# Diagonal LSTM over 16 images in two chains: one chain runs 13 steps ahead beside the second half's statistics, then the other takes two steps to its one

### Which function is being tuned?

```python
x = x + conv(group_norm(x), w_is, b_is, w_ss, b_ss)     # x: [16, 128, 64, 64], 32 groups of 4 channels
# conv: row i is shifted right by i, so that step t takes the pixels of one anti-diagonal (127 steps)
i_s = einsum('oi,bihw->bohw', w_is, skew(x)) + b_is
def step((h, c), ist):
    h_shift = h moved down by one row
    gates = ist + w_ss[:, :, 0] @ h_shift + w_ss[:, :, 1] @ h + b_ss
    o, f, i = sigmoid(gates[:, :3 * C]);  g = tanh(gates[:, 3 * C:])
    c = f * c + i * g
    h = o * tanh(c)
    return (h, c), h
# the group norm's mean and variance are over 4 channels and all 64 x 64 pixels of an image
```

### Which lines change?

- Five images' statistics (4, 8, 10, 12 and 14) are made on ScalarE: a sum by quarters (`Identity` with `accum_out`), then the sum of squares about the image's mean (`Square`, the same), 8 pieces of 1024 columns an image. VectorE keeps eleven images.
- Chain 0 makes steps 0 to 12 before chain 1 starts (LEAD 13). In these units VectorE has 32 chunks of `bn_stats` (four images) and ScalarE 32 pieces (four images), spread evenly. Then come (0, t0), (1, t), (1, t + 1) for t0 = 13 to 24, until chain 1 is one step behind, and from there the units alternate as before.
- A block is normalised in three shares (two if it has at most 16 rows), where it was two (one); the first instruction of a share moves between the cell and the hidden state of the unit, the rest of it stands behind the low part of the share before.
- A fourth stage buffer lies in chain 1's first two input buffers, and chain 1's blocks go through its three buffers in another order. Blocks 0 and 1 of chain 0 are stored between the image loads.

```diff
--- before.py
+++ after.py
@@ -18,10 +18,14 @@
 SUB = 512
 PIECES = 4
 NARROW = 16
-STAGES = 3
+STAGES = 4
 XBUF = 3
 HBUF = 2
-LEAD = 1
+LEAD = 13
+STORED_EARLY = {11: 0, 13: 1}
+CLOSE = 1
+WAIT = 0
+SCALAR_STATS = (4, 8, 10, 12, 14)
 SLOT = 128
 
...
 def plan_units():
 
-    units = [(0, t) for t in range(LEAD)]
-    for t in range(STEPS - LEAD):
-        units += [(0, t + LEAD), (1, t)]
-    return units + [(1, t) for t in range(STEPS - LEAD, STEPS)]
+    units, t = [(0, t) for t in range(LEAD)], 0
+    for t0 in range(LEAD, STEPS):
+        units.append((0, t0))
+        for _ in range(2 if t0 - t > CLOSE and t0 >= LEAD + WAIT else 1):
+            units.append((1, t))
+            t += 1
+    return units + [(1, t1) for t1 in range(t, STEPS)]
 
 
 UNITS = plan_units()
@@ -95,9 +102,18 @@
     LARGE.append(LARGE[-1] + (not small(_t)))
 
 
+VECTOR_STATS = [m for m in range(NB) if m not in SCALAR_STATS]
+
+
+def narrow(k):
+    return BLOCKS[k][3] <= NARROW
+
+
 def shares(k):
 
-    return 1 if k == 0 or BLOCKS[k][3] <= NARROW else 2
+    if k == 0:
+        return 1
+    return 2 if narrow(k) else 3
 
 
 def shares_to(k):
@@ -108,13 +124,19 @@
 
     if k + 1 == NBLK or i >= shares(k + 1):
         return None
-    each = B // shares(k + 1)
-    return i, i * each, each
+    bounds = [-(-B * part // shares(k + 1)) for part in range(shares(k + 1) + 1)]
+    return i, bounds[i], bounds[i + 1] - bounds[i]
+
+
+def one_add(k):
+
+    t0, n, _, _ = BLOCKS[k]
+    return small(t0) and small(t0 + n - 1)
 
 
 def adds_to(k):
 
-    return sum(1 if small(t0 + n - 1) else n for t0, n, _, _ in BLOCKS[:k + 1])
+    return sum(1 if one_add(j) else BLOCKS[j][1] for j in range(k + 1))
 
 
 def diagonal_lstm_program(nc, x, x_diag, w_all, b_is, b_ss, ident16, group_mean, out_diag):
...
-        stage = sb("stage", [P, STAGES, H * W], F32)
+        stage = sb("stage", [P, STAGES - 1, H * W], F32)
...
-        h_out = sb("h_out", [P, CH, B * (H + 1)], F32)
+        h_out = sb("h_out", [P, CH, Q * SLOT + B], F32)
...
+        def image_ap(m, start, size):
+
+            j = m % STAGES
+            whole = stage[:, j] if j < STAGES - 1 else x_raw[:, 1, 0:2].rearrange("p k n -> p (k n)")
+            return whole[:, start:start + size]
+
+        def x_buffer(c, k):
+
+            return (k + 2 * c) % XBUF
+
...
             def load_image(m):
                 if m >= STAGES:
-                    sp.wait_ge(s_stage_read, CHUNKS * (m - STAGES + 1))
+                    sp.wait_ge(s_stage_read[m % STAGES], CHUNKS * (m // STAGES))
                 for part in range(PIECES):
                     cols = slice(part * (H * W // PIECES), (part + 1) * (H * W // PIECES))
-                    sp.dma_start(stage[:, m % STAGES, cols], x[m, :, cols]).then_inc(s_stage[m % STAGES][part], 16)
+                    sp.dma_start(image_ap(m, cols.start, H * W // PIECES), x[m, :, cols]).then_inc(s_stage[m % STAGES][part], 16)
 
             def load(c, k):
                 n = OFFSET[k + 1] - OFFSET[k]
-                j = k % XBUF
+                j = x_buffer(c, k)
+                if c == 1 and j < 2 and k < XBUF:
+                    sp.wait_ge(s_stage_read[STAGES - 1], CHUNKS * (NB // STAGES))
                 if k >= XBUF:
                     sp.wait_ge(s_store[c][j], 16 * (k // XBUF))
                 sp.dma_start(x_raw[:, c, j, 0:n], x_diag[c, :, OFFSET[k]:OFFSET[k + 1]]).then_inc(s_x[c][j], 16)
...
             for m in range(B, NB):
                 load_image(m)
+                if m in STORED_EARLY:
+                    store(0, STORED_EARLY[m])
+                    load(0, STORED_EARLY[m] + XBUF)
             for k in range(XBUF):
                 load(1, k)
             for c, t in UNITS:
                 k, i = place(t)
-                if i + 1 == BLOCKS[k][1]:
+                if i + 1 == BLOCKS[k][1] and not (c == 0 and k in STORED_EARLY.values()):
                     store(c, k)
                     if k + XBUF < NBLK:
                         load(c, k + XBUF)
...
-            def image_stats(m):
-                if m >= 2:
-                    dve.wait_ge(s_moments, m - 1)
-                for part in range(CHUNKS):
-                    if part % (CHUNKS // PIECES) == 0:
-                        dve.wait_ge(s_stage[m % STAGES][part // (CHUNKS // PIECES)], 16 * (m // STAGES + 1))
-                    nc.vector.bn_stats(stats[:, m % 2, part, :],
-                                       stage[:, m % STAGES, part * SUB:(part + 1) * SUB]).then_inc(s_stage_read, 1)
-                dve.wait_ge(s_stage_read, CHUNKS * (m + 1))
-                nc.vector.bn_aggr(moments[:, m, :],
-                                  stats[:, m % 2].rearrange("p n k -> p (n k)")).then_inc(s_moments, 1)
+            def chunk_stats(n):
+
+                turn, part = divmod(n, CHUNKS)
+                m = VECTOR_STATS[turn]
+                read = s_stage_read[m % STAGES]
+                if part == 0 and turn >= 2:
+                    dve.wait_ge(s_moments, turn - 1)
+                if part % (CHUNKS // PIECES) == 0:
+                    dve.wait_ge(s_stage[m % STAGES][part // (CHUNKS // PIECES)], 16 * (m // STAGES + 1))
+                nc.vector.bn_stats(stats[:, turn % 2, part, :],
+                                   image_ap(m, part * SUB, SUB)).then_inc(read, 1)
+                if part + 1 == CHUNKS:
+                    dve.wait_ge(read, CHUNKS * (m // STAGES + 1))
+                    nc.vector.bn_aggr(moments[:, m, :],
+                                      stats[:, turn % 2].rearrange("p n k -> p (n k)")).then_inc(s_moments, 1)
 
...
-            def normalise(c, k, first, count):
-                src = block_ap(x_raw[:, c, k % XBUF], k)
-                dst = block_ap(x_norm[:, c], k)
+            def images_of(c, k, first, count):
+                return (block_ap(buf, k)[:, :, :, first:first + count] for buf in (x_raw[:, c, x_buffer(c, k)], x_norm[:, c]))
+
+            def each(c, k, v, first, count):
+
                 _, steps, _, rows = BLOCKS[k]
-                dve.wait_ge(s_x[c][k % XBUF], 16 * (k // XBUF + 1))
-                if rows <= NARROW:
-                    src, dst = (v[:, :, :, first:first + count] for v in (src, dst))
-                    m = slice(c * B + first, c * B + first + count)
-                    each = lambda v: v[:, m].unsqueeze(1).unsqueeze(1).to_broadcast([P, steps, rows, count])
-                    nc.vector.tensor_tensor(dst, src, each(mean), ALU.subtract).then_inc(s_centred[c], 1)
+                v = v[:, c * B + first:c * B + first + count]
+                return v.unsqueeze(1).unsqueeze(1).to_broadcast([P, steps, rows, count])
+
+            def normalise_first(c, k, part, first, count):
+
+                dve.wait_ge(s_x[c][x_buffer(c, k)], 16 * (k // XBUF + 1))
+                if narrow(k):
+                    src, dst = images_of(c, k, first, count)
+                    nc.vector.tensor_tensor(dst, src, each(c, k, mean, first, count), ALU.subtract).then_inc(
+                        s_centred[c], 1)
                     centred[c] += 1
+                else:
+                    normalise_image(c, k, first)
+
+            def normalise_rest(c, k, part, first, count):
+                if narrow(k):
+                    _, dst = images_of(c, k, first, count)
                     dve.wait_ge(s_centred[c], centred[c])
-                    nc.vector.tensor_tensor(dst, dst, each(rstd), ALU.mult).then_inc(s_norm[c], 1)
+                    nc.vector.tensor_tensor(dst, dst, each(c, k, rstd, first, count), ALU.mult).then_inc(s_norm[c], 1)
                     return
-                for b in range(first, first + count):
-                    m = c * B + b
-                    last = nc.vector.tensor_scalar(dst[:, :, :, b], src[:, :, :, b], mean[:, m:m + 1],
-                                                   rstd[:, m:m + 1], ALU.subtract, ALU.mult)
+                for b in range(first + 1, first + count):
+                    last = normalise_image(c, k, b)
                 last.then_inc(s_norm[c], 1)
+
+            def normalise_image(c, k, b):
+                src, dst = images_of(c, k, b, 1)
+                m = c * B + b
+                return nc.vector.tensor_scalar(dst, src, mean[:, m:m + 1], rstd[:, m:m + 1], ALU.subtract, ALU.mult)
 
...
             def start(c):
                 group_stats(c)
-                normalise(c, 0, 0, B)
+                normalise_first(c, 0, 0, 0, B)
+                normalise_rest(c, 0, 0, 0, B)
                 split_low(c, 0, 0, 0, B)
 
             for n, by in enumerate((2.0 ** 14, 2.0 ** 3, 2.0 ** -8, 0.0)):
                 nc.vector.memset(ones[32 * n:32 * n + 32, :], by)
-            image_stats(0)
+            early = CHUNKS * sum(m < B for m in VECTOR_STATS)
+            late = CHUNKS * len(VECTOR_STATS) - early
+            for n in range(CHUNKS):
+                chunk_stats(n)
             weight_scales()
             split_bias()
-            for m in range(1, B):
```

(96 more changed lines are left out.)

### What does the profiler show before the change?

The page is one execution under the profiler, slowest core; times in us unless marked ns, Lnnn a source line. Parts: engine busy times, 40 slices in busy tenths (PEclk is TensorE's granted clock), DMA queues, the critical chain, the costliest instruction groups (busy, mean ns, idle before and its releaser), DMA issues.

```text
span 1198.1 us, 22839 instructions
## 1 busy us (share of the span) xinstructions
PE 1049.5 (88%) x9380; PEld 728.3 (61%) x9380; DVE 987.9 (82%) x2375; ACT 644.5 (54%) x1266; POOL 13.4 (1%) x13
## 2 busy tenths in 40 slices
PE   1003778899999999999999999999999999999886
PEld 0003767888776665555444444555566678898886
DVE  8797888888888888878787778787877888888886
ACT  2001456666665656555554555555566666666654
POOL 3000000000000000000000000000000000000000
PEclk9555999999999999999999999999999999999998
DMA  9982121222212221211111111112111112111110
GB/s 368 408 315 99 54 77 59 67 75 85 90 54 75 87 88 61 100 66 66 66 66 67 66 64 64 60 60 91 57 65 73 56 49 76 67 58 50 53 43 29
DMA packets 28472, 107.14 MB, mean 89 GB/s; under 512 B 4048, under 2 KB 6736, under 8 KB 27344
## 3 DMA queue, kind: packets, MB, share of 16 engines
q1 hardware_dynamic: 28368, 105.69, 24.3%
HBM read 70.06 MB, written 35.62 MB: 88 GB/s over the span
## 4 chain that ended last, share of the span: by engine, by line
PE 59%; DVE 29%; issue 6%; ACT 4%; DMA 1%; SPq 0%; POOLq 0%; POOL 0%; DVEq 0%
PE gate L596 26%; PE gate L582 19%; PE gate L602 7%; PE gate L600 7%; DVE fio L383 4%; DVE x_norm L350 4%; ACT cell_g L487 4%; DVE cell_g L385 4%; DVE h_hi L398 3%; DVE h_lo L405 3%; DVE stats L283 3%; DVE h_out L403 2%; DVE x_lo L357 2%; DVE x_raw L423 2%; DMA bias_in<-in_b_ss 1%
## 5 line engine op out<-in xcount | busy, mean ns | idle before, releaser
L596 PE MATMUL gate<-h_hi,w_t 128*128 128x24 f16 (+31 forms) x4032 | 556.0, 275 | 45.3 <-DVE h_hi L398 25.6
L478 ACT ACTIVATE fio<-gate,bias,down 128x160 f32<-128x160 f32 (+29 forms) x576 | 333.9, 613 | 209.0 <-PE gate L602 207.8
L596 PEld LDWEIGHTS gate<-h_hi,w_t 128*128 128x128 f16 x4032 | 321.0, 98 | 194.7 <-DVE h_hi L398 34.7
L582 PE MATMUL gate<-x_hi,w_t 128*128 128x16 f16 (+32 forms) x2032 | 353.4, 274 | 0.0
L582 PE MATMUL gate<-x_lo,w_t 128*128 128x16 f16 (+32 forms) x1016 | 265.4, 274 | 0.0
L600 PE MATMUL gate<-h_lo,w_t 128*128 128x24 f16 (+31 forms) x1008 | 247.9, 275 | 0.0
L602 PE MATMUL gate<-h_lo,w_t 128*128 128x24 f16 (+31 forms) x1008 | 247.5, 275 | 0.0
L383 DVE TENSOR_TENSOR fio<-fio,cell_g 128x32 f32<-128x32 f32 (+32 forms) x254 | 175.7, 692 | 58.7 <-ACT cell_g L478 53.3
L582 PEld LDWEIGHTS gate<-x_hi,w_t 128*128 128x128 f16 x2032 | 177.6, 98 | 66.9
L487 ACT ACTIVATE cell_g<-cell_g 128x16 f32<-128x16 f32 (+32 forms) x254 | 106.3, 418 | 202.5 <-DVE cell_g L385 201.3
L398 DVE TENSOR_TENSOR h_hi<-fio,cell_g 128x16 f16<-128x16 f32 (+32 forms) x254 | 108.9, 429 | 118.8 <-ACT cell_g L487 118.8
(11 more groups left out here) (57 smaller groups left out, 278.8 us busy)
## 6 DMA issues: line engine op xcount, KB each, us to landing
stage<-in_x SPq DMA_DIRECT2D x64, 512.0 KB, 9.4
x_raw<-in_x_diag SPq DMA_DIRECT2D x4, 1024.0 KB, 4.8
out_diag<-x_raw SPq DMA_DIRECT2D x4, 1024.0 KB, 3.9
x_raw<-in_x_diag SPq DMA_DIRECT2D x4, 960.0 KB, 4.8
out_diag<-x_raw SPq DMA_DIRECT2D x4, 960.0 KB, 4.1
x_raw<-in_x_diag SPq DMA_DIRECT2D x4, 896.0 KB, 4.5
out_diag<-x_raw SPq DMA_DIRECT2D x4, 896.0 KB, 4.2
x_raw<-in_x_diag SPq DMA_DIRECT2D x4, 832.0 KB, 4.4
```

The costliest lines, as they stand in the source:

```text
L478: last = nc.scalar.activation(out, banks[c][g][:, 0:n], func, bias=bias[:, g:g + 1], scale=down[:, 0:1])
L582: last = nc.tensor.matmul(out[g][:, 0:m], w_t[:, l, g, IS, :], moving, start=not small(t) and number == 0, stop=t == 0 and number == 2, sk ...
L596: nc.tensor.matmul(out[g], w_t[:, l, g, part, :], h_hi[:, c, a + shift:a + shift + n], start=False, stop=False, skip_group_check=True)
```

### What were the times without the change?

| | us |
|---|---|
| median of 3 runs | 1200.25 |
| lowest, highest | 1199.95, 1200.72 |
| the profiled execution | 1199.98 |
| its span | 1198.1 |
| PE busy in the span | 1049.5 (88%) |
| DVE busy | 987.9 (82%) |
| ACT busy | 644.5 (54%) |

### Did it help?

The kernel now needs 0.62% less time.

| | us |
|---|---|
| before, median of 4 runs | 1200.32 (1199.95 to 1200.72) |
| after, median of 4 runs | 1192.51 (1192.50 to 1194.13) |
| ratio | 0.9938, 95% interval 0.9921 to 0.9955 |
| profiled execution, its span | 1192.50, 1190.4 |
| busy: PE, DVE, ACT | 1061.7 (89%), 991.7 (83%), 732.5 (62%) |

What follows compares the result with a forecast made beforehand. It took TensorE to wait for the second half's statistics on a full VectorE (61 to 102 us) and to be busy nearly throughout from about 300. Savings of 12 and 5 sum to 17 us: 1183 us, range 1170 to 1195.

Steps and rivals of the forecast that it cites:

- VectorE an image less in the first half, chain 0 forward by 4 us to 57: At the start: one image fewer on VectorE in the first half brings chain 0 forward by some 4 us, to 57.
- The lead bound by ScalarE, its end near 115 us, chain 1's first gates near 122: In the lead: ScalarE limits, 40 us for four images, 17 for thirteen units; chain 1's gates near 122, not 109.4.
- A round of three units (one of chain 0, two of chain 1) in 8.6 us: Twelve rounds after the lead: 5.8 us the first, 11.4 the last, 8.6 in the mean, 103 us in all.
- Its prices for the matmuls: In the rounds: TensorE takes 1.3 us for a small unit at half clock, 3.2 us for one of about 190 columns.
- the bubble: In each round: two neighbouring units of chain 1 depend on each other with nothing between, costing 1.5 to 2 us.
- The finer shares worth 5 us: Up to 300 us and in the tail: finer shares shorten the waits, saving 5 us more.
- 12 for start and rounds: Start to chain 1's step 24: reached at 225 us against 237, so 12 us saved.

### Why the forecast had the direction right and the size wrong

**The outcome.** The kernel went from 1200.3 to 1192.5 us. The main cause of the gain is that the first instruction of each background share now stands between a unit's cell and its hidden state, where VectorE waits for ScalarE's tanh: with this place alone (and the fourth stage buffer) the kernel took 1183.2 us, 17 us less. With the smaller shares too, three or two a block where it was two or one, it took 1181.7; with the smaller shares in the old place 1208.3. So between two kernels that differ in the place alone lie 26.6 us. With the place, the smaller shares and five images' statistics on ScalarE it took 1178.6. The main cause of what is missing is the lead of 13 steps with its twelve rounds of three units: it brought the kernel back from 1178.6 to 1192.5 us. So -18.3, -3.1 and +13.9 add up to -7.5, beside the measured -7.8; the kernel before, measured anew beside each group of runs, took 1200.0 to 1200.7, so these terms are good to about 1 us.

**VectorE an image less in the first half, chain 0 forward by 4 us to 57: it was 1.** Chain 0's first gates came at 56.5 us, but in the kernel before they had stood at 57.5 and not near 61. The transfers were the next limit: they ran at 408 GB/s in the mean from 25 to 60 us in both kernels, and VectorE waited for them for 6.5 us in the first 60 us of after, where it was 3.3 before:

```profile
DVE stats L327 <- DMA stage<-in_x: 6.5, 4, 2.8
```

**The lead bound by ScalarE, its end near 115 us, chain 1's first gates near 122: right within 2.3 us.** ScalarE's pieces began at 58.9, the last sum was read at 115.3 us and the gates came at 124.3. A piece took 1.04 to 1.13 us where 1.1 was estimated. Without the lead the same pieces ended at 97.4 us and chain 1 began at 105.2. So the 12 further steps of chain 0 cost 19 us here; beside statistics that fill an engine they are not free.

**A round of three units (one of chain 0, two of chain 1) in 8.6 us: this is the step that failed on this side.** The twelve took 9.5 us each, 114.5 us from chain 1's step 0 to its step 24 where 103 were forecast, and this with the help of the new background: in the kernel that has the lead and the moved statistics with the old background, a round took 10.4 us (chain 1 from 123.8 to 248.3). With the new background and neither lead nor moved statistics, the same stretch took 24 rounds of two units and 119.0 us. Twelve units of chain 0 less in the stretch were therefore worth only 4.5 us against the 19 that they cost. The windows of these two stretches, of after and then of the kernel without the lead, tell where it went:

```profile
124.30:238.80 114.50, 88.48 (x1366) 85.40 (x1363) 87.66 (x325) 65.29 (x176) 0.00 (x0) 0.89 0.19 58
```
```profile
109.40:228.40 119.00, 103.44 (x1863) 94.31 (x1861) 108.56 (x446) 76.08 (x219) 0.00 (x0) 1.00 0.22 68
```
TensorE has 15.0 us less to do, but is idle for 26.0 us instead of 15.6. Against the forecast, too, both parts of a round are longer. Its prices for the matmuls give 6.75 us a round (three units at 1.3 us in the first, at 3.2 in the last), and they took 7.4 (88.48 in twelve); it put the bubble at 1.9 us in the first and 1.8 in the last, and TensorE was idle for 2.2. So of the 11.5 us missing some 7.5 are matmul time and some 4 are idle time. In the waits, after first:

```profile
PE gate L708 <- DVE h_hi L458: 18.4, 12, 3.0
```
```profile
PE gate L708 <- DVE h_hi L460: 9.5, 19, 0.8
PE gate L708 <- DVE h_hi L458: 5.7, 18, 0.7
```
One wait in each round, 1.5 us in the mean, up to 3.0. The forecast named this bubble, at 1.5 to 2 us, and had the size of this wait right; the rest of the idle time are other waits, 5.9 us of them for the low part of the input. What it left out is who else stands in the bubble. The timeline of a long wait, chain 1 from step 4 to step 5:

```profile
140.55 0.35 ACT L538 ACTIVATE fio<-gate,down 128x120 f32<-128x120 f32 x1
...
141.34 0.28 DVE L483 TENSOR_TENSOR x_raw<-x_raw,h_out 128x128 f32<-128x128 f32 x1
141.54 0.35 DVE L417 TENSOR_TENSOR x_lo<-x_norm,x_hi 128x192 f16<-128x192 f32 x1
141.81 0.64 DVE L412 TENSOR_SCALAR x_norm<-x_raw,mean,rstd 128x96 f32<-128x96 f32 x2
142.36 0.23 DVE L443 TENSOR_TENSOR fio<-fio,cell_g 128x80 f32<-128x80 f32 x1
...
143.44 0.82 PE L708 MATMUL gate<-h_hi,w_t 128*128 128x48 f16 x16 [2.57 <-DVE h_hi L458]
```
The gates of step 4 are ready at 140.9, and the cell's products start at 142.4: VectorE is still with chain 0's unit before and with the background (the sum of x, a low part, two images normalised). The path from chain 1's first unit to its second then holds this work of VectorE too, and TensorE stands for 2.57 us with chain 0's next products behind the waiting ones. "TensorE: Matmul & The Clock Gate" of the Trainium skill says in "Step-by-step: what each phase is for" that matmuls stay in program order and only weight loads are pulled ahead; by that rule chain 0's products can't fill the wait, and the trace agrees.

With the rounds put at steps 37 to 48 of chain 0, at a granted clock of 0.98, the kernel took 1200.8 us, 8.3 more, and TensorE idled 17.2 us in them. So two neighbouring units of one chain cost without small units and without a low clock, though there 10.3 us of the wait were for ScalarE to empty the PSUM banks. Extra matmuls where TensorE waits raised the clock in the lead, from 0.50 to 1.00 in 76 to 96 us, and in the first rounds from 0.74 to 0.79, and left the time at 1193.8, beside 1192.5. How the 11.5 us divide between unit size, clock (0.89 in the mean) and waits stays open; the stretch was 4.3 us shorter with the extra matmuls, and this is the most that was seen of the clock.

**The finer shares worth 5 us: this is the term that was sized wrong, by more than three times.** With their new number and new place alone the kernel took 1181.7 us, 18.3 less: 8.9 up to chain 1's step 24, 13.5 up to step 40 (of which 11.8 are left at step 92), and 18.0 at the end. The forecast took them for shorter waits, up to 300 us and in the tail, and had a row of TensorE's idle time for the tail only. The runs showed that smaller pieces are not what pays: in the old place they made the kernel 8 us slower (1208.3). Two costs of them can be read. One is a fixed part of each instruction. In the kernel before, 96 columns took 0.26 us and 256 took 0.42, that is 0.16 us for 160 columns more and about 0.16 us for none; "VectorE: DVE Perf Modes" of the Trainium skill, in its section on the TRN2 errata, says that there is such a fixed cost for each instruction, and the trace agrees. The other is larger. A block of eight images divides by three into shares of three, three and two, and the images lie side by side, so that a share of three is read and written in runs of three values. The same 768 columns, as four images in the kernel before and as three images in the one with the number of shares alone (behind the bar: busy us in all, mean ns of one instruction):

```profile
L357 DVE TENSOR_TENSOR x_lo<-x_norm,x_hi 128x768 f16<-128x768 f32 x8 | 7.6, 951 | 0.0
L460 ACT CAST x_hi<-x_norm 128x768 f16<-128x768 f32 x8 | 6.6, 826 | 6.5 <-DVE x_norm L350 6.5
```
```profile
L417 DVE TENSOR_TENSOR x_lo<-x_norm,x_hi 128x768 f16<-128x768 f32 x8 | 10.4, 1306 | 0.0
L528 ACT CAST x_hi<-x_norm 128x768 f16<-128x768 f32 x8 | 10.7, 1340 | 0.0
```
Two images (512 columns) took 0.69 and 0.66 us, as 512 columns in the kernel before (0.68 and 0.62). In all, the low parts went from 89.4 to 121.3 us on VectorE and the high parts from 79.0 to 125.2 us on ScalarE, with 62 instructions more of each; the fixed part accounts for some 10 us of the first (an estimate, 62 times 0.16). Shares of two images were not tried, and how the 8 us divide between the two costs is not shown. VectorE was busy for 1010.8 us with the smaller pieces instead of 987.9.

What gives the 17 us is the place. The wait for the tanh stands in every unit, 0.47 us of it in the mean, 118.8 us in all; the new place fills part of it (77.3 left) with work that before stood on the path from one unit's hidden state to the next unit's cell. The path is shorter by it where TensorE is not the limit, which was so in about 190 us at the start and 170 at the end, and not in the tail alone: with the place alone chain 1 is 6.9 us ahead of before at step 24, 11.5 at step 40, 9.8 at step 92 and 16.8 at the end.

**The sum.** Forecast: 12 for start and rounds, 5 for the shares, 17. Measured: the lead, the rounds and the moved statistics together cost 10.8, the shares gave 18.3. Two large errors of opposite sign left the direction right, and that is luck: what the forecast named as the main gain is a loss.

### What carries over to other kernels?

When an in-order engine waits at a fixed place of each step, one background instruction about as long as the wait, moved into that place, is worth more than dividing the background: here 17 us against -8 for the division alone. Where the background is divided, look at the shape of a part as well as at its size: three images cost more than four on both engines, 1.31 against 0.95 us and 1.34 against 0.83 us for the same columns. Before one of two interleaved chains is allowed to run ahead, price the way back: two neighbouring units of one chain expose its whole latency, with the other chain's vector work in it, once for each step that has to be caught up. And work put beside an engine that is full moves the limit to the engine that takes it: ask what those steps cost there.

### What did the runs show of the hardware?

The granted clock in the nearly idle first 109 us differs between executions. Kernel before, then finer shares alone, with nearly the same work on every engine:

```profile
60.00:109.00 49.00, 2.00 (x28) 1.72 (x28) 45.28 (x100) 1.34 (x5) 1.64 (x1) 0.50 0.65 244
```
```profile
60.00:109.00 49.00, 2.00 (x28) 1.72 (x28) 45.53 (x105) 1.36 (x7) 1.64 (x1) 1.00 0.63 245
```
It costs this kernel nothing that can be measured: of seven executions of the kernel before, two had a mean clock of 0.957 and took 1199.8 and 1200.0 us, five had 0.996 and took 1199.9 to 1200.4 us. One reason lies in the size of the units: 25-column matmuls of the state start about 27 ns apart at 0.50 as at 1.00 (a group of 16 takes 0.58 us in both traces, and the next group starts 0.43 us after its start), while 113-column ones start 96 ns apart at 0.50 and 50 ns at 1.00. "TensorE: Matmul & The Clock Gate" of the Trainium skill, section "What's actually happening", has the lower clock as the state of an idle TensorE; one of these two traces agrees. In the other the clock does not fall in 84 us with 4.2 us of matmuls, and the measurement decides; what made the difference was not tried.
